# Macaron block on eight cores: leaner score selection, division on GpSimd, and a reordered way into the second FFN

**Trace summary.** The page is one execution under the profiler, slowest core; times in us unless marked ns, Lnnn a source line. Parts: engine busy times, 40 slices in busy tenths (PEclk is TensorE's granted clock), DMA queues, the critical chain, the costliest instruction groups (busy, mean ns, idle before and its releaser), DMA issues. The chain is left out here.

```text
span 709.0 us, 8699 instructions; the slowest of 8 cores (700.5 to 709.0 us)
## 1 busy us (share of the span) xinstructions
PE 610.6 (86%) x3312; PEld 478.5 (67%) x3312; DVE 516.8 (73%) x883; ACT 427.1 (60%) x443; POOL 96.9 (14%) x88
## 2 busy tenths in 40 slices
PE   1597999999999999905898389898996699999997
PEld 1275777787788888804686256455565499998886
DVE  6989999999969997136349599969745547554542
ACT  5689998999789998013478635445542234443330
POOL 0000000000000000025536125333450000000000
PEclk9998999999999999965899558869998689999999
DMA  9933444444676635075500211101015335555541
GB/s 270 323 144 148 186 170 178 174 183 179 219 262 195 224 126 209 40 248 179 135 9 11 66 58 60 31 11 50 31 38 180 96 119 166 165 170 177 179 149 59
DMA packets 31561, 99.57 MB, mean 140 GB/s; under 512 B 4224, under 2 KB 5376, under 8 KB 31168
## 3 DMA queue, kind: packets, MB, share of 16 engines
q1 hardware_dynamic: 31136, 98.50, 41.2%
q0 software_dynamic: 384, 0.52, 0.3%
HBM read 72.79 MB, written 26.21 MB: 140 GB/s over the span
## 5 line engine op out<-in xcount | busy, mean ns | idle before, releaser
L319 ACT ACTIVATE f_wf<-f_wf 128x2048 f32<-128x2048 f32 (+1 forms) x144 | 244.5, 1764 | 11.5 <-DVE f_wf L435 10.4
L569 PE MATMUL f_ps<-f_xt,f_hilo 128*128 128x512 f32 x528 | 126.5, 396 | 4.2 <-DVE f_hilo L458 4.2
L600 PE MATMUL f_ps<-f_hilo,f_ht 128*128 128x512 f32 x528 | 120.6, 389 | 0.0
L569 PEld LDWEIGHTS f_ps<-f_xt,f_hilo 128*128 128x128 f32 x528 | 100.9, 191 | 28.4 <-DVE f_hilo L458 4.6
L600 PEld LDWEIGHTS f_ps<-f_hilo,f_ht 128*128 128x128 f32 x528 | 99.1, 188 | 21.1
L762 DVE TENSOR_TENSOR f_hilo<-f_wf,f_hilo 128x1024 fp32r<-128x1024 f32 x44 | 53.9, 1225 | 40.1 <-ACT f_hilo L851 40.0
L851 ACT ACTIVATE f_hilo<-f_wf 128x1024 fp32r<-128x1024 f32 x44 | 46.4, 1055 | 38.3 <-PE f_ps L927 31.7
L902 PE MATMUL f_ps<-f_xt,f_hilo 128*128 128x256 f32 x528 | 67.7, 285 | 0.0
L902 PEld LDWEIGHTS f_ps<-f_xt,f_hilo 128*128 128x128 f32 x528 | 65.9, 195 | 0.2
L927 PE MATMUL f_ps<-f_hilo,f_ht 128*128 128x512 f32 x264 | 62.4, 395 | 0.0
L927 PEld LDWEIGHTS f_ps<-f_hilo,f_ht 128*128 128x128 f32 x264 | 49.2, 187 | 11.8
(11 more groups left out here) (171 smaller groups left out, 828.1 us busy)
## 6 DMA issues: line engine op xcount, KB each, us to landing
f_wf<-codes SPq DMA_DIRECT2D x44, 512.0 KB, 4.1
weights<-f_wf SPq DMA_DIRECT2D x44, 512.0 KB, 2.7
f_wf<-weights SPq DMA_DIRECT2D x44, 512.0 KB, 3.5
qk_wnat<-w_qkv SPq DMA_DIRECT2D x12, 512.0 KB, 4.3
at_wnat<-w_o SPq DMA_DIRECT2D x8, 512.0 KB, 3.5
f_under_h<-x SPq DMA_DIRECT2D x4, 512.0 KB, 8.3
f_under_x<-x SPq DMA_DIRECT2D x1, 2048.0 KB, 10.3
x<-f_under_x SPq DMA_DIRECT2D x8, 256.0 KB, 3.0
```

The costliest lines, as they stand in the source:

```text
L319: act.activation(chunk(i), chunk(i), ACT.Prelu, scale=scale, bias=bias, alpha=alpha).then_inc(s_chain, 1)
L569: pe.matmul(out, w[wi][:, k, :], xt[:, xi, k, :], start=(k == 0 and wi == 0 and xi == 0), stop=False)
L600: ins = pe.matmul(out, ht[:, hi, j, t * P:(t + 1) * P], w[wi][:, jj, :], start=(j == 0 and hi == 0 and wi == 0), stop=False)
```

**Starting point.**

| | us or share |
|---|---|
| profiled execution / its span | 710.7 / 709.0 |
| TensorE busy | 610.6 (86%) |
| VectorE busy | 516.8 (73%) |
| ScalarE busy | 427.1 (60%) |
| GpSimd busy | 96.9 (14%) |
| first scores of attention to last value product | 402.6 to 526.9 |
| output projection, from its start to the first up product | 526.8 to 570.7 |
| second FFN from there to the end | 570.7 to 709.0 |

**Reference program.**

```python
x = x + 0.5 * ffn(layernorm(x))
x = x + attn(layernorm(x))
x = x + 0.5 * ffn(layernorm(x))

def ffn(x1):      # H = 2752; w_up, w_down from 4-bit codes; LoRA of rank 16
    x2 = relu(x1 @ w_up + b_up + x1 @ up_a @ up_b)
    return x2 @ w_down + b_down + x2 @ down_a @ down_b

def attn(h):      # 32 heads of 32, 8 key heads, rotary q and k
    scores = q @ k.T / sqrt(32)
    masked = where(causal, scores, NEG)
    chunk_max = masked.reshape(b, 32, s, 32, 16).max(-1)
    _, topk_idx = top_k(chunk_max, 8)
    allowed = causal & (chunk in topk_idx | k_pos < 128 | k_pos > q_pos - 128)
    return softmax(where(allowed, scores, NEG)) @ v @ wo.T
```

**Modification.** In attention, the flag that bars the other core's keys becomes row 96 of the first score product too, filled once by a transfer, so that the chunk maxima hold it already. The negated row maximum is taken from the eight largest. The constant of the penalties is moved into the host's table, so that each penalty is one operation. The multiplication by the inverse sums goes from VectorE to GpSimd. The last value product is written into another PSUM bank, and does not wait for the copy of the one before. In the second FFN's head, the first loads start once the score products of all G and the values of seven are done, with weight unit 0 ahead of `up_a` and `b_up` later; the weight buffer changes its place with `xt`; the fourth projection group comes ahead of the first transposes, and VectorE's steps for `up_b` and `x_lo` come later.

```diff
@@ -34,7 +34,7 @@
...
 CHUNK = 16
-BIG = 1e30
+BIG = 2.0 ** 100
 SCALE = float(HD) ** -0.5
...
@@ -639,12 +639,12 @@
...
         hilo = m.sb("hilo", [P, 4, 2, UNIT], F32R)
-        xt = m.sb("xt", [P, 2, DK, OWN], F32R)
+        wf = m.sb("wf", [P, 4, UNIT])
         upb = m.sb("upb", [STACK, HP], F32R)
...
         early = m.sb("early", [P, sum(EARLY_SIZES)])
-        wf = m.sb("wf", [P, 4, UNIT])
+        xt = m.sb("xt", [P, 2, DK, OWN], F32R)
         upa = m.sb("upa", [P, DK, 4, RANK], F32R)
...
@@ -713,12 +713,11 @@
...
     def load_first(sp):
+        load_weights(sp, 0)
         sp.dma_start(upa_raw, d["up_a"]).then_inc(s_lora[0], 16)
-        load_weights(sp, 0)
         sp.dma_start(upb_raw[0:STACK, :], d["up_b"][0:STACK, :]).then_inc(s_lora[1], 16)
...
             load_weights(sp, n)
-        sp.dma_start(bup[:, 0:HT], d["b_up"]).then_inc(s_bias, 16)
         sp.dma_start(dna_raw, d["down_a"]).then_inc(s_lora[2], 16)
...
@@ -728,6 +727,7 @@
...
                 sp.dma_start(y_rows[:, t, cols], res[:, t, cols]).then_inc(s_store, 16)
+        sp.dma_start(bup[:, 0:HT], d["b_up"]).then_inc(s_bias, 16)
         sp.dma_start(bdn[:], d["b_down"].to_broadcast([P, D])).then_inc(s_res, 16)
...
@@ -867,8 +867,8 @@
...
         w_hi(2)
+        deviation(1)
         x_hi(0)
-        deviation(1)
         x_hi(1)
...
@@ -1073,6 +1073,7 @@
...
                 pool.memset(va[:, :, :, ones], 1.0).then_inc(s_ones, 1)
+            pool.dma_start(qa[96:97, :, :, :].rearrange("p g h n -> p (g h n)"), d["flagrow"]).then_inc(s_rows, 16)
             for c in range(2 * PER):
...
@@ -1082,7 +1083,7 @@
...
                 pool.dma_start(ka[96:128, i, :], d["keyrows"]).then_inc(s_rows, 16)
-            pool.wait_ge(s_rows, 16 * NKV)
+            pool.wait_ge(s_rows, 16 * (NKV + 1))
...
@@ -1253,7 +1254,7 @@
...
     N = NKV
-    FLAG = 96 + 2 + 16
+    FLAG = 96
     FROM = [max(0, (j - FIRST) * P) for j in range(QT)]
...
@@ -1278,10 +1279,9 @@
...
         left = m_.sb("left", [P, GROUP, NC])
-        pen = m_.sb("pen", [P, GROUP, 16])
+        m_.sb("spare", [P, 72])
         own = m_.sb("own", [P, GROUP, 16])
         ownsum = m_.sb("ownsum", [P, 2, GROUP])
-        mh = m_.sb("mh", [P, GROUP], F32R)
         added = m_.sb("added", [P, OT, GROUP, P])
...
@@ -1308,7 +1308,7 @@
...
         f2 = second_ffn(nc, ctx, f2_tiles, identf, x, d, w_dram, out)
-        LINKS = 7
+        LINKS = 3
         PER = OT * LINKS
...
@@ -1317,6 +1317,10 @@
...
             return slice(h * HD, (h + 1) * HD)
+
+        def values(G):
+
+            return psc[:, GROUP - 1, :] if G == N - 1 else po
...
@@ -1331,7 +1335,8 @@
...
-            sp.wait_ge(s_pv, N)
+            sp.wait_ge(s_st, EXPS * N)
+            sp.wait_ge(s_pv, N - 1)
             f2.load_first(sp)
...
@@ -1346,6 +1351,10 @@
...
                                    ownsum[:, nth(G, t) % 2, :].unsqueeze(2).to_broadcast([P, GROUP, P]), ALU.mult).then_inc(s_edge, 1)
+
+            def divide(G):
+                pool.wait_ge(s_inv, G + 1)
+                pool.tensor_tensor(o[:, G % 2, :], raw[:, 0:OWN], raw[:, OWN:2 * OWN], ALU.mult).then_inc(s_o, 1)
...
@@ -1359,6 +1368,8 @@
...
             for G in range(N):
+                if G >= 2:
+                    divide(G - 2)
                 if G < N - 1:
...
@@ -1373,6 +1384,7 @@
...
             for G in range(N - 2, N):
+                divide(G)
                 o_lo(G)
...
@@ -1399,7 +1411,7 @@
...
                 after(act, s_o, G)
-                act.activation(raw[:], po[:, 0:2 * OWN], ACT.Copy).then_inc(s_raw, 1)
+                act.activation(raw[:], values(G)[:, 0:2 * OWN], ACT.Copy).then_inc(s_raw, 1)
...
@@ -1447,33 +1459,29 @@
...
                 dve.wait_ge(s_cm, 2 * turn + 2)
-                others = cm[:, :, 0:OTHER // CHUNK]
-                seq.link(dve.tensor_scalar(others, others, flag[:, 0, 0:1], None, ALU.add))
-                mx = added[:, t, :, 96]
-                seq.link(dve.tensor_reduce(mx, cm[:, :, 0:nc_t], AX.X, ALU.max, negate=True))
-                seq.link(dve.tensor_copy(mh[:], mx))
-                dve.tensor_tensor(added[:, t, :, 97], mx, mh[:].bitcast(F32), ALU.subtract)
                 for h in range(GROUP):
...
                 seq.link(ins)
+                high = added[:, t, :, 97]
+                dve.tensor_scalar(high.bitcast(F32R), m8[:, :, 0], -1.0, None, ALU.mult)
                 for h in range(GROUP):
...
                 seq.link(ins)
-                seq.link(dve.tensor_scalar(pen[:], left[:, :, 8:24], 1e38, -BIG, ALU.is_lt, ALU.mult))
-                dve.tensor_tensor(own[:], pen[:], older[:, 2 + t, :].unsqueeze(1).to_broadcast([P, GROUP, 16]), ALU.mult)
-                seq.link(dve.tensor_tensor(added[:, t, :, 98:114], pen[:], older[:, t, :].unsqueeze(1).to_broadcast([P, GROUP, 16]), ALU.mult))
+                dve.scalar_tensor_tensor(out=added[:, t, :, 98], in0=m8[:, :, 0], scalar=-1.0, in1=high, op0=ALU.mult, op1=ALU.subtract)
+                kept = left[:, :, 8:24]
+                dve.scalar_tensor_tensor(out=own[:], in0=kept, scalar=1e38, in1=older[:, 2 + t, :].unsqueeze(1).to_broadcast([P, GROUP, 16]),
+                                         op0=ALU.is_lt, op1=ALU.mult)
+                seq.link(dve.scalar_tensor_tensor(out=added[:, t, :, 99:115], in0=kept, scalar=1e38,
+                                                  in1=older[:, t, :].unsqueeze(1).to_broadcast([P, GROUP, 16]),
+                                                  op0=ALU.is_lt, op1=ALU.mult))
...
-            def divide(G):
+            def invert(G):
                 dve.wait_ge(s_raw, G + 1)
                 dve.reciprocal(raw[:, OWN:2 * OWN], raw[:, OWN:2 * OWN]).then_inc(s_inv, 1)
-                dve.wait_ge(s_inv, G + 1)
-
-                after(dve, s_ol, G - 1)
-                dve.tensor_tensor(o[:, G % 2, :], raw[:, 0:OWN], raw[:, OWN:2 * OWN], ALU.mult).then_inc(s_o, 1)
             for t in reversed(range(OT)):
...
@@ -1482,8 +1490,8 @@
...
                 if G >= 1:
-                    divide(G - 1)
-            divide(N - 1)
+                    invert(G - 1)
+            invert(N - 1)
...
@@ -1495,11 +1503,10 @@
...
             f2.lora_low(dve, 0)
-            f2.lora_high(dve, 1)
             f2.w_lo(dve, 0)
...
             f2.moments(dve, seq, 0, 0)
-            f2.lora_low(dve, 1)
+            f2.lora_high(dve, 1)
             f2.w_lo(dve, 1)
...
@@ -1508,13 +1515,14 @@
...
             f2.moments(dve, seq, 1, 0)
-            f2.x_lo(dve, 0)
+            f2.lora_low(dve, 1)
             f2.w_lo(dve, 2)
...
             f2.normal(dve, 1)
+            f2.x_lo(dve, 0)
             f2.x_lo(dve, 1)
...
@@ -1529,7 +1537,7 @@
...
                         after(pe, s_cm, 2 * nth(G, t) - 1 + h // 2 if nth(G, t) else 0)
-                    pe.matmul(psc[:, h, 0:keys], qa[0:96, G, h, t * P:(t + 1) * P], ka[0:96, G, 0:keys],
+                    pe.matmul(psc[:, h, 0:keys], qa[0:97, G, h, t * P:(t + 1) * P], ka[0:97, G, 0:keys],
                               start=True, stop=False)
...
@@ -1567,10 +1575,13 @@
...
-                    after(pe, s_raw, G)
+                    if G == N - 1:
+                        pe.wait_ge(s_cm, 2 * OT * N)
+                    else:
+                        after(pe, s_raw, G)
                 v = va[:, j, G, 0:HD] if sums else va[:, j, G, HD:2 * HD]
                 for h in range(GROUP):
-                    ins = pe.matmul(po[head(h), sums * OWN + FROM[j]:(sums + 1) * OWN], v, prob[:, G % 2, h, AT[j]:AT[j] + WIDE[j]],
+                    ins = pe.matmul(values(G)[head(h), sums * OWN + FROM[j]:(sums + 1) * OWN], v, prob[:, G % 2, h, AT[j]:AT[j] + WIDE[j]],
                                     start=(j == 0), stop=(j == QT - 1))
...
@@ -1609,8 +1620,8 @@
...
             project_out(1, 0)
+            project_out(1, 1)
             f2.turn(pe, 0)
-            project_out(1, 1)
             f2.turn(pe, 1)
...
@@ -1690,13 +1701,13 @@
...
     edge = ((k <= q) & (k // CHUNK == q // CHUNK)).astype(np.float32)
-    older = np.concatenate([(c < rel), (c < rel + 8), (c == rel), (c == rel + 8)], axis=1).astype(np.float32)
+    older = np.concatenate([(c < rel), (c < rel + 8), (c == rel), (c == rel + 8)], axis=1) * np.float32(-BIG)
     key = np.arange(SEQ)
     rows = np.zeros((32, SEQ), np.float32)
-    rows[0:2] = 1.0
+    rows[0] = key < OTHER
+    rows[1:3] = 1.0
     for j in range(16):
-        rows[2 + j] = key // CHUNK == 8 + j
-    rows[18] = key < OTHER
+        rows[3 + j] = key // CHUNK == 8 + j
     host["keyrows"] = rows
...
@@ -1710,6 +1721,7 @@
...
         mine["flag"] = np.full((P, OWN // P * GROUP), barred, np.float32)
+        mine["flagrow"] = np.full((1, NKV * GROUP * OWN), barred, np.float32)
         mine["edge"] = edge if late else np.zeros_like(edge)
...
         maps.append({n: np.ascontiguousarray(a) for n, a in mine.items()})
```

**Outcome.** New time over old: 0.9558, so faster.

The median went from 724.78 us (711.0 to 734.14, ten runs) to 686.37 us (679.78 to 699.64, ten runs). The ratio is 0.9558, with a 95% interval of 0.9542 to 0.9574: 4.4% faster, or 31.5 us of 712 us. Either kernel also has runs at a second level, 11 to 23 us higher, which are in the medians and which the ratio and the 712 us leave out. The profiled execution took 680.63 us, with spans of 673.2 to 678.9 us over the cores.

What follows compares the result with a forecast made beforehand. VectorE was taken to bound the second FFN's head and, with TensorE close behind, attention. Terms 11 + 1 + 8, with 2 to 4 for the clock, gave 22 to 24 us of 713; predicted 692 us, 679 to 708.

Steps and rivals of the forecast that it cites:

- The head of the second FFN: From the fourth projection group to the up products: these start about 11 us earlier, 14 if TensorE's clock stays high.
- The start of attention: Selections before attention's first round: 2 to 3 us saved, counted within attention's 6 to 10 us.
- The last value product without its wait: End of attention: the last value product no longer waits, saving 1 us.
- VectorE's relief: Attention: 16 selections lose some 0.9 us each, 8 key heads a 433 ns multiplication, freeing about 18 us of VectorE.
- Attention's gain: Attention: TensorE then bounds most rounds, saving 6 to 10 us; less low-clock time adds 2 to 4 us.
- The strongest way to the other side: GpSimd's multiplications delay VectorE, TensorE's clock falls, early loads gain nothing: attention loses about 12 us, kernel 728 us; slower: 0.04.

**Why the prediction was right, and which term was too small.**

It was forecast that the kernel gets faster by 22 to 24 us of 713, to 692 us (679 to 708); it got faster by 31.5 us of 712, and the median is 686.37. Direction and range hold. The sum itself gives 689 to 691, and like for like (712 less 31.5) the kernel stands at 680.5, so the stated 692 is 11 us too high and the median flatters it. One term of the sum was too small by 8 to 10 us.

**Main cause of the outcome.** VectorE's time in an attention round went from above TensorE's to below it. In the kernel before, the three rounds that ended with a wait for VectorE took 14.8, 13.5 and 14.8 us, each 0.73 us more than VectorE's busy time in it (14.11, 12.79 and 14.07 us), where TensorE at the full clock needs 11.5. In the changed kernel VectorE is busy for 9.71 us in a round of 11.47, which TensorE fills. So TensorE had to wait before and does not now, and its clock, which fell behind the waits, now holds. Attention went from 124.2 to 103.5 us, with VectorE 23.9 us less busy. With only the old selection put back the changed kernel lost 19 us, and with 19.4 us of VectorE operations that nothing reads it lost 17 us. VectorE's time here is its own work and the time for which GpSimd's subtraction holds it up. Both slowed kernels had such holds again, so how much of the gain belongs to either is not shown.

**The head of the second FFN (forecast 11 us, or 14 at a high clock): right.** Loads ahead of the last value product, the fourth projection group straight behind the third, and VectorE's first residual addition without the wait for `up_b` took the stage from 43.7 to 32.4 us, 11.3 us less. The loads left 3.1 us earlier against the first projection product, where 4 were forecast. The second transposes were forecast at 25.7 us behind the first projection product and came at 26.3 us. Alone on the old kernel this part took 8.4 us off the whole time (0.9883, 0.9865 to 0.9901).

**The start of attention (2 to 3 us): about right.** The stretch with the selections ahead of the first round fell from 15.4 to 13.5 us, by 1.9.

**The last value product without its wait (1 us): about right.** TensorE's wait of 0.8 us ahead of it is gone.

**VectorE's relief (about 18 us): too small, 23.9.** The short operations of the selection were priced by their own length. Three of them stood for 2.27, 2.17 and 2.31 us each, until a GpSimd subtraction of 2.36 us was done; without those about 6 us the relief is 17.6 us. With the subtraction in four pieces the old kernel had no hold over 1 us and gained 2.9 us (0.9959, 0.9939 to 0.9978), but VectorE's busy time fell by 3.1 us only, as more operations were held for a shorter time; two of its rounds at the full clock still took 12.9 and 13.7 us and ended with waits of 1.25 and 2.06 us. So the long holds were not needed for the waits, and what all the holding costs stays open. The Trainium skill's page "SBUF — State Buffer", section "Who interferes with whom", says that VectorE and GpSimd share a pair of ports as an exclusive lock for a whole instruction, against VectorE instructions with two SBUF inputs or in a two-port mode; the trace agrees: the held ones were a difference and a product of two SBUF tiles and a comparison with a constant in SBUF, and a reciprocal of one input kept its 1.75 us inside a GpSimd subtraction of 2.37 us in the changed kernel.

**Attention's gain (6 to 10 us, and 2 to 4 us for the clock in the whole kernel): the step that failed.** It was reasoned that with VectorE relieved "TensorE then bounds most rounds", and that the little by which VectorE had been ahead of it was all there was to gain. A window with 18.94 and 18.13 of 20 us busy at a clock of 0.91 was read as the typical one. Measured were 20.7 us. From the second-score products on, TensorE lost 8.2 us of waits, and 859 products kept it busy for 100.15 us before and 89.51 us after, at a mean clock of 0.84 and 0.93. The 20 us just ahead of the window that was read look otherwise (TensorE busy throughout at a clock of 0.66, VectorE for 14.12 us):

```profile
460.00:480.00 20.00, 20.00 (x139) 10.84 (x139) 14.12 (x52) 9.05 (x16) 6.95 (x7) 0.66 0.08 27
```

Behind a wait of 3.21 us, products ran for 16 us at 0.50 to 0.55, the lower of the two levels (1.2 of 2.4 GHz), 49 and 51 in 8 us instead of the 75 to 86 of rounds at the full clock, and in that time VectorE waited in its turn. So two engines, near each other in work, did not overlap as the larger of the two. An estimate from five rounds of the old kernel, which took 73.5 us where the changed kernel takes 57.4: VectorE's busy time with its gaps is 64.5 + 5 x 0.73 = 68.2 us, so 10.8 of the 16.1 us are VectorE's time above TensorE's, and 5.3 us are time in which VectorE too stood still, nearly all of it in the slow round. The forecast had both terms too small.

The Trainium skill's page "TensorE: Matmul & The Clock Gate", section "What's actually happening", puts it so: the throttled clock is the default and activity releases it. The trace agrees: the level fell behind TensorE's waits and returned while it was busy, and in the changed kernel, with waits of under 0.5 us in all, it was 1.00 in every window from 436.6 to 508.6 us.

**The strongest way to the other side (728 us; its 12 us on 713 are 725) did not come about.** GpSimd's divisions (0.73 us each) hold nothing up, and they bring nothing either: with the division back on VectorE the kernel measured 0.9572 of the kernel before (0.9553 to 0.9591), against 0.9558 (0.9542 to 0.9574) for the whole change. VectorE was not busy for 1.8 us of a round, and 0.43 us of that went unnoticed.

**What stays open.** How much would come back if only the clock were held. A filler of 2.63 us of idle products ahead of the first long wait changed nothing (1.0009, 0.9984 to 1.0034), since TensorE came early to the next round and waited 3.30 us there. A filler in five rounds gave 0.9983 (0.9963 to 1.0003), with one fall left that made a round 20.8 us long instead of 12.8. Neither bears out a gain from the clock by itself, and the 10.6 us less of busy time is a reading of traces that cannot be added to the waits as a cause of its own. Open too is where VectorE's time must fall to hurt: with the idle VectorE operations it was as busy over attention as in the old kernel (100.5 and 100.2 us), but attention took 116.3 us and not 124.2.

**What to carry to other kernels.**

Where two engines have nearly the same work in a round, compute each one's time per round, with the gaps between its operations and the time for which it is held up, and find which is larger. Cutting the larger one below the other can be worth more than the difference, since the clock falls behind TensorE's waits go too (here 16.1 us over five rounds, of which 10.8 were the difference); below that line a further cut brought nothing. Read the clock over many rounds and not in one window, and list the shortest and longest of each short VectorE operation beside its mean, for those that stand for the length of a GpSimd instruction. Filling a wait with idle products only moved it here, as the engine that was waited for stayed behind.

**What was not expected of the hardware.**

- A VectorE subtraction of four elements a partition took 2.27 us instead of 0.17 beside a GpSimd subtraction of 128x1024; two to four holds of 1.9 to 2.3 us came on each core. Four quarter subtractions in its place left more operations stretched, to 0.5 to 0.9 us each.
- A wait of 1.87 us was followed by a stretch at the low level in the kernel with fillers (43 products in 8 us at 0.50), and one of 1.87 us in the old kernel by some 3 us of it; waits of 0.29 us, and one of 1.55 us in the kernel with idle VectorE operations, were followed by none.
- About 7 us of idle bf16 products in TensorE's stream cost no time in a kernel in which VectorE was behind.
